# Threshold search with four tiles on VectorE summed by TensorE, and stored weight halves in the scan stages

**Profiler page.** One profiled execution on the slowest core, in us unless ns is written; L12 is line 12 of the kernel. 1 busy time (PEld: TensorE's weight loads), 2 busy tenths in 40 slices (PEclk: granted clock), 3 DMA queues, 4 the chain that ended last, 5 costly groups with the idle time before them and its releaser, 6 DMA issues.

```text
span 2914.6 us, 36546 instructions
## 1 busy us (share of the span) xinstructions
PE 2389.8 (82%) x12216; PEld 1868.3 (64%) x12216; DVE 2028.0 (70%) x3132; ACT 1596.3 (55%) x3341; POOL 1147.3 (39%) x986
## 2 busy tenths in 40 slices
PE   6986889858888866888889799998799998975058
PEld 4334337657777655777777578886678886764046
DVE  3642743659989657989853577875677875489896
ACT  1451551257787227887620276665176665499952
POOL 3022026343243514233357547674547674531100
PEclk9698799969999978999999899999999999985579
DMA  6214122120110111021023201121201121210000
GB/s 214 45 54 147 35 62 80 40 76 23 48 37 23 55 55 39 13 62 30 26 62 99 71 26 55 48 62 44 58 26 55 48 62 44 70 47 21 4 1 29
DMA packets 86257, 152.83 MB, mean 52 GB/s; under 512 B 8664, under 2 KB 17496, under 8 KB 85944
## 3 DMA queue, kind: packets, MB, share of 16 engines
q1 hardware_dynamic: 86072, 150.50, 18.1%
HBM read 135.33 MB, written 14.75 MB: 51 GB/s over the span
## 4 chain that ended last, share of the span: by engine, by line
PE 48%; DVE 18%; ACT 14%; issue 8%; POOL 1%; DVEq 0%; ACTq 0%; POOLq 0%
PE ps L659 42%; PE ps L673 5%; ACT tables L1402 5%; DVE m L1638 2%; DVE m L1664 2%; DVE f_lo L1464 2%; ACT m L1266 1%; DVE m_front L1585 1%; PE ps L798 1%; DVE loose L1567 1%; DVE f_hi L1463 1%; ACT L1266 1%; ACT m L1245 1%; DVE stat L1479 1%; ACT tables L1235 1%
## 5 line engine op out<-in xcount | busy, mean ns | idle before, releaser
L599 POOL TENSOR_SCALAR w_hi<-w_in 128x512 fp32r<-128x512 f32 x408 | 331.8, 813 | 1176.8 <-PE ps L659 614.7
L600 POOL TENSOR_TENSOR w_lo<-w_in,w_hi 128x512 fp32r<-128x512 f32 x408 | 607.6, 1489 | 34.0
L659 PE MATMUL ps<-hT_hi,w_lo 128*128 128x512 f32 x864 | 364.7, 422 | 28.5 <-DVE a L1509 12.3
L659 PE MATMUL ps<-hT_lo,w_hi 128*128 128x512 f32 x864 | 347.2, 402 | 0.0
L659 PE MATMUL ps<-hT_hi,w_hi 128*128 128x512 f32 x864 | 347.0, 402 | 0.0
L1664 DVE TENSOR_TENSOR_SCAN m<-m,m 128x1028 f32<-128x1028 f32 x128 | 315.9, 2468 | 10.3 <-ACT m L1266 3.1
L659 PEld LDWEIGHTS ps<-m,tables 128*128 128x128 f32 x2048 | 258.0, 199 | 53.6 <-ACT tables L1235 25.5
L659 PE MATMUL ps<-m,tables 128*128 128x128 f32 x2048 | 263.2, 284 | 33.0 <-ACT tables L1235 32.8
L673 PE MATMUL ps<-tables,m 128*128 128x128 f32 x1024 | 145.2, 285 | 99.4 <-DVE m L1664 71.4
L1235 ACT ACTIVATE tables<-ps 128x512 f32<-128x512 f32 x256 | 139.1, 593 | 147.2 <-PE ps L673 147.1
L1266 ACT ACTIVATE m<-m_rows,negA 128x256 f32<-128x256 f32 x512 | 217.8, 504 | 0.4
(11 more groups left out here) (256 smaller groups left out, 5269.1 us busy)
## 6 DMA issues: line engine op xcount, KB each, us to landing
w_in<-units SPq DMA_DIRECT2D x419, 256.0 KB, 2.6
stack_scratch<-a SPq DMA_DIRECT2D x48, 256.0 KB
a<-stack_scratch SPq DMA_DIRECT2D x64, 192.0 KB, 4.4
m<-bc_scratch SPq DMA_DIRECT2D x16, 512.0 KB, 5.4
out<-x_sb SPq DMA_DIRECT2D x2, 1024.0 KB, 4.3
tables<-small SPq DMA_DIRECT2D x1, 1143.0 KB, 10.3
x_sb<-x SPq DMA_DIRECT2D x4, 256.0 KB, 3.4
x_sb<-x SPq DMA_DIRECT2D x1, 1024.0 KB, 7.9
```

The source lines that it names most:

```text
L599: c["did"](nc.gpsimd.tensor_scalar(w_hi[:, r], raw, 1.0, 1.0, ALU.mult, ALU.mult), s["unit_hi"])
L600: c["did"](nc.gpsimd.tensor_tensor(w_lo[:, r], raw, w_hi[:, r].bitcast(F32), ALU.subtract), s["unit_split"])
L659: ins = T.matmul(out, lhsT, rhs, start=start, stop=stop)
```

**Starting point.**

| what | us |
|---|---|
| median of 3 runs | 2920.8 |
| the profiled execution, device time | 2916.4 |
| its span, first to last instruction | 2914.6 |
| PE, DVE, ACT, POOL busy | 2389.8, 2028.0, 1596.3, 1147.3 |
| mean granted TensorE clock | 0.904 of full |

**Reference program.**

```python
x = x + attn_a(ln(x))      # 32 heads of 16
x = x + ffn(ln(x))         # gate and up 512 -> 1376, silu(gate) * up, down 1376 -> 512, with biases
x = x + attn_b(ln(x))      # state-space layer: conv, a scan over 512 tokens with 1024 x 16 states
x = x + ffn(ln(x))         # the same feed-forward weights again
x = x + gqa(ln(x))
x = x + lora(ln(x))
x = x + topk_ffn(ln(x))
x = x + lora(ln(x))

def topk_ffn(x):
    s = silu(x @ w_gate.T)               # 1376 values in each row
    _, idx = top_k(-abs(s), 688)         # the 688 smallest magnitudes of a row
    s[idx] = 0
    return (s * (x @ w_up.T)) @ w_down.T
```

**Change tried.** It has two parts.

**The search.** `K_DVE` becomes `[2, 2]`: DVE compares four tiles, ACT four. The comparison on DVE no longer accumulates. It writes +0.5 or -0.5 for each element in bf16 (`k_low`), and PE sums these: the new `sums` multiplies an identity (`k_ident`, bf16) with 8 chunks of 172 columns (`K_CHUNK`) of a tile, all added into the same 172 columns of PSUM, 16 matmuls for the two tiles of a batch. `update` then reduces 2 x 172 columns of PSUM on DVE, and makes one comparison for all four tiles in place of two. PSUM banks 6 and 7 are taken by the sums, so the up projections rotate through six banks, and PE does half a projection after each `sums`, a whole one in a round. POOL's last three down units (k = 8, 9, 10) are split only after both thresholds, since their buffers hold `k_low`. `threshold` has two late tiles in each batch (it was three and two).

**The weight halves.** While the feed-forward stage of batch 0 runs, SP stores both halves of the 31 units in DRAM (`halves_scratch`, 62 stores of 256 KB). In the scan stages SP loads the halves straight into `w_hi` and `w_lo` (two DMAs of 256 KB for a unit), and POOL doesn't split those 62 uses. POOL waits for a stored slot before it overwrites it.

```diff
-K_DVE = [1, 2]
+K_DVE = [2, 2]
+K_CHUNK = INTER // 8
+K_BANKS = 6
...
+            def load_halves(u):
+                slot, n = u % RING, halves[u]
+                if n == 0:
+                    for r in range(2):
+                        sp.wait_ge(half_out[r], 32 * len(range(r, len(wanted), 2)))
+                if n >= 4:
+                    sp.wait_ge(half_in[n % 4], 32 * (n // 4))
+                sp.wait_ge(s["unit_used"], u - RING + 1)
+                for part, dst in enumerate((w_hi, w_lo)):
+                    sp.dma_start(dst[:, slot].bitcast(F32), halves_d[halves_at[order[u]], part]).then_inc(half_in[n % 4], 16)
...
+                ready = raw_units[n - RING_IN]
+                if n >= RING_IN and stored[ready]:
+                    k = stores[ready]
+                    if k >= 2:
+                        sp.wait_ge(half_out[k % 2], 32 * (k // 2))
+                    for part, src in enumerate((w_hi, w_lo)):
+                        sp.dma_start(halves_d[halves_at[order[ready]], part], src[:, ready % RING].bitcast(F32)).then_inc(half_out[k % 2], 16)
...
+                    if direct[u]:
+                        continue
...
+                        if k == RING:
+                            pool.wait_ge(s["k_thr"], B)
...
+                def sums(b, n):
+                    o = claim(K_BANKS + b, summed[b])
+                    for t in range(K_DVE[b]):
+                        pe.wait_ge(less[b], K_DVE[b] * n + t + 1)
+                        for r in range(INTER // K_CHUNK):
+                            ins = T.matmul(o[:, t * K_CHUNK:(t + 1) * K_CHUNK], k_ident, k_low[b][t][:, r * K_CHUNK:(r + 1) * K_CHUNK],
+                                           start=r == 0, stop=(r + 1) * K_CHUNK == INTER)
+                    ins.then_inc(total[b], 1)
+
+                for n in range(K_BITS):
+                    for b in range(B):
+                        sums(b, n)
+                        if n < B * TT * len(TK_W):
+                            up(n, b)
...
-                        last = before(n, b, t, 2)
-                        if last:
-                            dve.wait_ge(less[last[0]], last[1])
-                        V.tensor_scalar(k_junk[:, (n + b + t) % 2], k_abs[b][t], k_cand[:, b].bitcast(F32)[:, t:t + 1], None, ALU.is_lt, ALU.add,
-                                        accum_out=k_cnt[:, b, t:t + 1]).then_inc(less[b], 1)
+                        V.tensor_scalar(k_low[b][t], k_abs[b][t], k_cand[:, b].bitcast(F32)[:, t:t + 1], 0.5, ALU.is_lt, ALU.subtract)\
+                            .then_inc(less[b], 1)
...
-                    dve.wait_ge(less[b], m * (n + 1))
-                    go(V.tensor_scalar(k_no[:, b, 0:m], k_cnt[:, b, 0:m], TOPK - 0.5, bit, ALU.is_ge, ALU.mult))
+                    dve.wait_ge(total[b], n + 1)
+                    did(V.tensor_reduce(k_diff[:, b, 0:m], ps[:, K_BANKS + b, 0:m * K_CHUNK].rearrange("p (t c) -> p t c", t=m), AX.X, ALU.add), summed[b])
                     dve.wait_ge(count[b], (TT - m) * (n + 1))
-                    did(V.tensor_scalar(k_no[:, b, m:], k_diff[:, b, m:], 2.0 * TOPK - INTER - 0.5, bit, ALU.is_ge, ALU.mult))
+                    did(V.tensor_scalar(k_no[:, b], k_diff[:, b], -0.5, bit, ALU.is_ge, ALU.mult))
```

More of the change, by code:

```diff
@@ L257, in hybrid_layers @@
     order = [u for it in items for u in item_units(it)]
+    direct = [it[0] == "scan" for it in items for _ in item_units(it)]
+    wanted = sorted({order[u] for u in range(len(order)) if direct[u]})
+    halves_at = {name: k for k, name in enumerate(wanted)}
+    stored = [order[u] in halves_at and order[u] not in order[:u] for u in range(len(order))]
+    raw = [sum(not d for d in direct[:u]) for u in range(len(order) + 1)]
+    raw_units = [u for u in range(len(order)) if not direct[u]]
+    stores = [sum(stored[:u]) for u in range(len(order) + 1)]
+    halves = [sum(direct[:u]) for u in range(len(order) + 1)]
     down_units = [u for u, name in enumerate(order) if name[0] in ("fd", "mo", "td")]
@@ L274, in hybrid_layers @@
         max_in = [s["a_max_in_0"], s["a_max_in_1"]]
-        cand, less, count = ([s[f"k_{n}_{b}"] for b in range(B)] for n in ("cand", "less", "count"))
+        cand, less, count, total, summed = ([s[f"k_{n}_{b}"] for b in range(B)] for n in ("cand", "less", "count", "sum", "summed"))
         stack_out = [s["a_stack_out_0"], s["a_stack_out_1"]]
@@ L284, in hybrid_layers @@
         ra_lo = sb("ra_lo", [P, HC * EW], F32R)
+        negA_at = nc.sbuf_base
         negA = sb("negA", [P, DT * N_ST])
@@ L297, in hybrid_layers @@
         sd = sb("sd", [P, TT])
+        f_at = [nc.sbuf_base]
         f_hi = sb("f_hi", [P, 2, 512], F32R)
+        f_at.append(nc.sbuf_base)
         f_lo = sb("f_lo", [P, 2, 512], F32R)
@@ L375, in hybrid_layers @@
         k_junk = k_eq.bitcast(BF16).rearrange("p (a c) -> p a c", a=2)
+        k_ident = nc.alloc_sbuf_tensor_at("k_ident", [P, P], BF16, offset=negA_at, align_bytes=4)[:, :]
+        k_low = [[k_junk[:, 0], k_junk[:, 1]]]
+        k_low.append([nc.alloc_sbuf_tensor_at(f"k_low_{n}", [P, INTER], BF16, offset=base, align_bytes=4)[:, :] for n, base in enumerate(f_at)])
         k_sign = k_rank.bitcast(BF16).rearrange("p (a c) -> p a c", a=2)
@@ L423, in hybrid_layers @@
         stack_d = nc.dram_tensor("stack_scratch", (B, 2, A_HEADS, 3, A_DK, L), F32, kind="Internal").ap()
+        halves_d = nc.dram_tensor("halves_scratch", (len(wanted), 2, P, 512), F32, kind="Internal").ap()
         bc_d = nc.dram_tensor("bc_scratch", (B, N_ST, L), F32, kind="Internal").ap()
@@ L680, in unit @@
                 assert order[u] == name, (order[u], name)
-                pe.wait_ge(s["unit_split"], u + 1)
+                if direct[u]:
+                    pe.wait_ge(half_in[halves[u] % 4], 32 * (halves[u] // 4 + 1))
+                else:
+                    pe.wait_ge(s["unit_split"], raw[u] + 1)
                 return w_hi[:, u % RING], w_lo[:, u % RING]
@@ L1069, in topk, with up @@
             def topk(_):
-                for j, w in enumerate(TK_W):
+                def up(n, part):
+                    j, b, t = n // (B * TT), n // TT % B, n % TT
+                    o = claim(n % K_BANKS, s["k_up_kept"]) if part == 0 else ps[:, n % K_BANKS]
+                    w, rows_w = TK_W[j], slice(t * P, (t + 1) * P)
+                    for k in range(2 * part, 2 * part + 2):
+                        hi, lo = unit(("tu", j, k), k)
+                        mm3(o[:, 0:w], hT_hi[:, b, k, rows_w], hT_lo[:, b, k, rows_w], hi[:, 0:w], lo[:, 0:w],
+                            k == 0, k == HC - 1, s["k_up"] if k == HC - 1 else None)
+                    if part and n % (B * TT) == B * TT - 1:
+                        release(HC)
+                def sums(b, n):
[7 more added lines that the diff above has]
+                for n in range(K_BITS):
                     for b in range(B):
-                        for t in range(TT):
-                            rows(claim(b * TT + t, s["k_up_kept"]), [("tu", j, k) for k in range(HC)], hT_hi[:, b], hT_lo[:, b], t, w, s["k_up"], b)
-                    release(HC)
+                        sums(b, n)
+                        if n < B * TT * len(TK_W):
+                            up(n, b)
                 def turn_tile(q):
@@ L1879, in threshold @@
                     late, thr = c_b[:, m:], c_b.bitcast(F32)
-                    k_low, k_high, k_up = (k_late[:, n, 0:TT - m] for n in range(3))
+                    k_lower, k_high, k_up = (k_late[:, n, 0:TT - m] for n in range(3))
                     dve.wait_ge(cand[b], K_BITS + 1)
-                    for r in range(B):
-                        dve.wait_ge(less[r], K_DVE[r] * K_BITS)
                     for t in range(m, TT):
@@ L1926, in topk @@
                     V.memset(k_cand[:, b], 1 << K_BITS - 1).then_inc(cand[b], 1)
-                before = counted(lambda b: range(K_DVE[b]))
+                assert 2 * TOPK == INTER
+                did(V.tensor_copy(k_ident, ident))
                 for n in range(K_BITS):
```

56 lines of the change are left out of this document (35 added, 21 removed).

**Effect.** Change in run time: -1.5%.

The changed kernel takes 2873.9 us in the median of four runs (2866.3 to 2877.5), the kernel before 2919.4 in the median of its four; the ratio is 0.9846 with a 95% interval of 0.9811 to 0.9882, so 34 to 55 us were gained. The forecast was 2882, range 2849 to 2912, faster. The profiled execution has a span of 2873.9 us at a mean clock of 0.925.

What follows compares the result with a forecast made beforehand. The search was taken as bound by ACT's tiles; in the scans DVE was busiest, no engine full. Terms -22 - 1 + 3 - 20 + 2 = -38 us against the 2920.8 us median gave 2882 us, range 2849 to 2912.

Steps and rivals of the forecast that it cites:

- The search, DVE's side: Search: comparison 0.94 us, DVE needs 6.0 us in 24 rounds and bounds them; ACT's 5.70 bounds the other seven.
- The search, PE's side: Search: PE needs 5.6 to 6.6 us a round, taken 5.9; new waits on PE cost nothing at full clock.
- The search, POOL's side: Search: 16 POOL splits collide with DVE's comparisons, 0.9 us each, 14 us in all, bounds 0 and 30.
- The rival in which each split holds DVE for its whole length: Search: 16 splits cost 1.9 us each, 30 us; search 215 us, kernel 2899 us; chance 0.10.
- The scan stages: Both scan stages: 62 fewer POOL splits stop slowing DVE, -20 us together, bounds 0 and 38.
- The two discounts: Scan stages: some 12 of 40 us not gained at stage and second-half starts; PE comes up to DVE, leaving 20.
- The rival that the scans give all back: Scan stages: ACT and PE set the pace, only the search counts; -18 us, 2903 us; chance 0.15.
- Stores and loads: Feed-forward stage and scans: late units cost +2 us (0 to 15), DMA share 0.9 at worst; scan loads hidden.
- Around the search: Thresholds and after: one accumulating pass fewer against one more reduction, -1 us; three late down-unit splits, +3 us (0 to 6).
- The rival on PE's clock: Search: PE falls to half clock; +102 us if lasting, a fifth of rounds gives 2911 us; chance 0.08.
- The sum of -38: Whole kernel: search -22, around it -1 and +3, scans -20, stores and loads +2.

Runs made afterwards that it cites:

- the accumulating kernel: Kernel before with four tiles on DVE but its accumulating comparison, no sums on PE, no halves: 2948.6 us, ratio 1.0124, search 245.5 us.
- doubling: Changed kernel with each of the 16 POOL splits in the search done twice: search 216.1 us, ratio 0.9902 to the kernel before.
- POOL's time put back: Also "POOL kept busy": changed kernel, POOL repeating its 62 scan-stage splits on unused buffers; ratio 0.9941 to the kernel before, second scan stage 336.3 us.
- search only: Kernel before plus the search part alone, no halves stored or loaded: 2900.6 us, ratio 0.9967 to the kernel before.
- halves only: Kernel before plus the weight halves alone, search unchanged: 2883.6 us, ratio 0.9900 to the kernel before.

**Why the prediction was right.**

**The search, DVE's side** (24 rounds at 6.05 us, seven at 5.70, 185 us): right. The comparison was taken at 0.94 us and has 0.936; the reduction at 0.52 and has 0.51; a round was 6.01. Choosing the row of the same kind of operation between bounds of 0.88 and 1.65 decided the sign, as the accumulating kernel shows: at 1.57 us a comparison the search takes 245 us. For the seven rounds without a product the reason was wrong: ACT's 5.70 us were to bound them. Two of the seven are the first two rounds, and in the five at the end, behind the last splits, DVE was the later one and went on at its own 5.40, while ACT ran without a pause at 5.70 and ended 2.4 us behind it.

**The search, PE's side** (5.6 to 6.6 us a round, taken 5.9; no cost by the waits): it held, with room to spare. The matmuls of 172 columns start 0.077 us apart at full clock, where 0.09 to 0.12 was taken; with the 2.7 us of a projection that makes some 5.2 us a round (an estimate from these two). PE is busy for 163 of 199 us, at 0.91 clock where above 0.9 was said, and DVE hardly waits for the sums: the line of the reduction has 0.1 us idle ahead of it in the whole search.

**The search, POOL's side** (16 x 0.9 = 14 us, bounds 0 and 30): 17.3 by the rounds, 17.1 by doubling, so the term was 0.2 us a split too small. The undisturbed rounds made up for it: 16 x 6.01 + 8 x 5.84 + 7 x 5.40 = 180.7 us where 185 were taken. With the collisions, 1.4 us less for short first and last rounds and 2.4 us by which ACT ends behind DVE, that is the 199.0 us measured. The rival in which each split holds DVE for its whole length falls: +17, not +30, for a doubling.

**The scan stages** (-20, bounds 0 and 38): right in mechanism, too small by 8.4 us. DVE got its medians back in the first three quarters: the mean of the scan is 2.30 us in each of them and 2.57 in the last. POOL's time put back took most of the gain away in the second stage. The two discounts were both real. The first five groups of each stage gained nothing, 34.7 and 34.9 us as in the earlier trace rows:

```profile
624.60:659.30 34.70, 25.35 (x139) 22.07 (x140) 20.76 (x16) 32.16 (x83) 0.00 (x0) 0.82 0.30 107
1097.70:1132.60 34.90, 25.67 (x154) 22.10 (x154) 22.38 (x16) 33.20 (x85) 0.00 (x0) 0.85 0.05 16
```

And DVE waits longer for PE, 28.1 us in the first stage in place of 17.5 (us, times, longest):

```profile
DVE m L1705 <- PE ps L713: 28.1, 9, 9.7
```

But PE's share was overcharged: of the 23 us by which DVE is less busy in the second stage 15.7 came, where I had let through 10 of 20. The rival that the scans give all back falls.

**Stores and loads** (+2, 0 to 15): nothing. From the same operation of DVE at the start of the feed-forward stage to the same at its end 90.6 us passed before and 90.7 after, at a DMA share of 0.68 where 0.9 was the worst case. The halves land later than a raw unit's 2.6 us, but PE has no wait for a DMA in the scan stages (KB each, median us to landing):

```profile
w_hi<-halves_scratch SPq DMA_DIRECT2D x62, 256.0 KB, 3.4
w_lo<-halves_scratch SPq DMA_DIRECT2D x62, 256.0 KB, 3.8
```

The +3.1 us ahead of the first scan look like this term and are not: "search only", without any store, has 624.4 us there, and "halves only", with all of them, 611.3. Of the 3.1 us 1.4 lie in the opening, whose code is the same in all kernels. The rest lies behind the feed-forward stage, most of it where the clock was at its lower level for 3 us from 545 us on; "halves only", with the same stores, has no such fall there and takes as long as the kernel before. How much the opening differs show the windows of 100 to 200 us, of the kernel before, of the changed one and of "halves only":

```profile
100.00:200.00 100.00, 93.51 (x456) 33.90 (x452) 61.08 (x72) 63.48 (x122) 7.38 (x8) 0.85 0.21 51
```

```profile
100.00:200.00 100.00, 91.29 (x476) 32.16 (x476) 60.67 (x72) 66.53 (x128) 15.10 (x16) 0.93 0.21 54
```

```profile
100.00:200.00 100.00, 89.96 (x496) 33.35 (x495) 62.24 (x75) 67.81 (x130) 15.12 (x16) 1.00 0.21 54
```

**Around the search** (-1 and +3): the step from ACT's last pass to the first down projection took 23.0 us in place of 22.0, so +1. What failed is that nothing else was expected behind the search: 6.4 us by the lower clock at the end. The rival on PE's clock looked at the search alone, where the clock fell, but never for long: the mean is 0.91.

The sum of -38 against -41 in the profiled executions and -45 in the medians: the scans' 8 us too little and the clock's 6 too much nearly cancel. That the sum came so close is in this part luck.

**What to carry to other kernels.**

When a loop is bound by how many tiles each engine has, moving one pays only if the other engine's price of a tile is low enough; work out both rounds, here 5.7 against 6.0 or 7.9 us, before the move. An engine with a small share of the time can still be the costly one by what it does to its neighbour: here 62 splits that POOL need not repeat shortened two stages by 28 us, of which the neighbour's mean against its median had shown an upper limit (some 40 us) beforehand. Judge a part by its own stage: gains of 7 us were plain there, and lost in the spread of whole times.

**What was not expected of the hardware.**

- The same code took from 440 us ("halves only") to 474 us ("POOL kept busy") up to one operation of DVE at the start of the first feed-forward stage, with a granted clock in its second hundred microseconds of 1.00 and 0.72. The runs of one kernel spread as widely, 2900 to 2932 us in one set of 17 of the kernel before; whether by their opening, the profiled executions alone can't tell.
- Moving unrelated work earlier in the program changed the last 140 us by up to 6 us, in steps that repeat (133, 138, 139, 141). They go with how long the clock is at its lower level near the end, 7 us or 17 to 21.
- An accumulating comparison on DVE (1.64 us) never stretched beside POOL, the plain one (0.94 us) did up to 2.05 us, on tiles of the same size in the same loop.
- 64 matmuls of 86 columns in a round took PE no longer than 32 of 172: 164 and 163 us busy in the search.
